# Expert tiles that gather their rows by a slot table, rows returned in the order of node and choice, and unread products in the gate stages

## The chip, the cores and the metric

The kernel runs on one core of a Trainium2 chip. The metric is the device time of one execution in microseconds (us), lower is better. Three runs of the kernel before took 2328.54, 2306.24 and 2328.37 us, median 2328.37. The profiled execution is a run of its own.

## The reference

A node matrix `x` (3125 nodes, 256 features, float32) goes through four residual blocks; each reads the layer norm of x and adds its result to x:

```python
x = x + gnn0(layernorm(x), edge_weight, ..., src, dst)     # sum over edges, two products, leaky relu
x = x + ffn0(layernorm(x), ...)     # 32 experts, hidden 64, the best one of each node
x = x + gnn1(layernorm(x), edge_attr_8, ...)               # attention over the edges, 8 heads
x = x + ffn1(layernorm(x), ...)     # 8 experts, hidden 1024, the best two, weighted by a softmax

# ffn0: idx = argmax(x @ router_w.T + router_b);  out = relu(relu(x @ W1[idx] + b1[idx]) @ W2[idx] + b2[idx])
# ffn1: scores = x @ Wg.T + bg;  p, idx = softmax(top2(scores))
#       out = sum over the two of p * (relu(x @ W1[e].T + b1[e]) @ W2[e].T + b2[e])
```

The change touches the two mixture-of-experts blocks, named `m0` (ffn0) and `m1` (ffn1).

## The kernel before, in words

Nodes are tiled as NT = 25 tiles of P = 125 rows. `moe` runs for m0 and for m1, each time five stages with a barrier between them (each is one `nc.Block`):

1. `gate_scores` (names m0g, m1g). DVE normalises a node tile into one of 4 slots `hs`, PE turns it (two transposes), ACT copies it to `hT`, PE makes the scores with the gate's weights, DVE adds the bias. POOL copies each normalised tile into `s.h`, which stays in SBUF. SP meanwhile writes zeros over the whole of `x_dram` (7.3 MB for m0, 8.4 MB for m1).
2. `choose` (m0c, m1c). DVE finds each node's best (or best two) experts in a chain of single steps, each of which waits for the last (`link`); two pairs of PE products rank the nodes within an expert; the result is `m.place`, for each node and choice the slot in a list sorted by expert, padded to whole expert tiles, and `m.expert`, the expert of each tile.
3. `expert_tiles` (m0e; 56 tiles of 128 slots) or `split_expert_tiles` (m1e; 32 tiles of 256 slots, SUB = 2 pieces of 128). POOL first scatters the rows of `s.h` into `x_dram` by `m.place`, 25 indirect DMAs for m0 and 50 for m1, and SP waits for all of them (`sent`) before it loads a row. Then each tile: SP loads rows and the expert's weights, PE turns the rows, two products with a bias and relu between them, and ACT stores the result to `y_dram`. In m1e each float32 operand is split into two parts, with three PE products for one: ACT makes the first part, DVE the rest. PE's order per tile there is `turns(q+2)`, then `up(b)` of tile q+1 and `down(b)` of tile q in turn.
4. `gather_back` (m0b, m1b). POOL gathers the rows of `y_dram` by `m.place`, 25 or 50 indirect DMAs with a ring of 8 buffers, DVE adds each to x (m1: times its probability). m0b also takes row statistics and builds tables of the attention on DVE; m1b's SP stores x to the output after every 5 node tiles.

Between m0 and m1 the attention runs, with its own indirect gathers on POOL (L1795). Before m0 lies the first graph block. The change touches neither.

The loop helper `stages` issues parts of several tiles in turn: a part with lead 2 works two tiles ahead of a part with lead 0. Semaphore counts carry credits: `free(q)` is met when the buffer of tile q is free, `done(q)` when tile q is made.

Of the kernel before, what the change touches and what calls it, by code (L numbers as in the profile page):

```python
# [27 lines left out]
ds = bass.ds  # L28
# [769 lines left out]

FIRST_SPARE, SPARE = 96, 128 - P
# [36 lines left out]
def moe(nc, t, s, m, out=None):  # L836
# [3 lines left out]
    with ExitStack() as c:  # L840
# [5 lines left out]
        m.x_dram = nc.dram_tensor(f"{m.name}_x_dram", (rows + SPARE * m.top * NT, D), F32, kind="Internal").ap()  # L846
        m.y_dram = nc.dram_tensor(f"{m.name}_y_dram", (rows + SPARE * m.top * NT, D), F32, kind="Internal").ap()
        gate_scores(nc, t, s, m)
        choose(nc, s, m)
        if m.wide:  # L850
            split_expert_tiles(nc, t, s, m)
        else:
            expert_tiles(nc, t, s, m)
        gather_back(nc, t, s, m, out)


def gate_scores(nc, t, s, m):

    EX = m.experts
    with ExitStack() as c:  # L860
# [6 lines left out]
        loaded, zeroed, h_in, h_kept, carry, turned, copied, scored, kept = (  # L867
            sem(nm) for nm in ("ld", "z", "h", "hk", "ca", "tr", "cp", "sc", "kp"))
        scale_link, var_ok, std_ok = (sem(nm) for nm in ("sl", "vr", "sd"))
        block = c.enter_context(nc.Block())  # L870
        flat = m.x_dram[0:m.tiles * m.rows, :].rearrange("x f -> (x f)")
        piece = s.zero.shape[1]
        whole = m.tiles * m.rows * D // 128
        flat = flat.rearrange("(p y) -> p y", p=128)
        cuts = [(a, min(a + piece, whole)) for a in range(0, whole, piece)]

        @block.sync
        def _(sp):
            sp.dma_start(gate[:, :, :], t[m.name + "_gate"].rearrange("(k p) e -> p k e", p=128)).then_inc(loaded, 16)
            sp.dma_start(bias[:, :], t[m.name + "_gate_b"].to_broadcast([P, EX])).then_inc(loaded, 16)  # L880
            for a, b in cuts:
                sp.dma_start(flat[:, a:b], s.zero[:, 0:b - a]).then_inc(zeroed, 16)
            spare = m.y_dram[m.tiles * m.rows:, :].rearrange("x f -> (x f)").rearrange("(p y) -> p y", p=128)
            sp.dma_start(spare, s.zero[:, 0:2 * SPARE * m.top * NT]).then_inc(zeroed, 16)
            sp.wait_ge(zeroed, 16 * (len(cuts) + 1))

        @block.tensor
        def _(pe):
            def turns(q, k, loop):
                pe.wait_ge(h_in, done(q, RING))  # L890
# [6 lines left out]
            def scores(q, k, loop):  # L897
                pe.wait_ge(copied, done(q, RING))
                pe.wait_ge(kept, free(q))
                for kc in range(KC):  # L900
                    last = nc.tensor.matmul(s.bank[RING + k][0:P, 0:EX], h_t[:, k, kc, 0:P], gate[:, kc, :],
                                            start=(kc == 0), stop=(kc == KC - 1))
# [3 lines left out]
            pe.sem_inc(scored, RING)  # L906
            pe.wait_ge(loaded, 32)
# [559 lines left out]
def gather_back(nc, t, s, m, out=None):  # L1467
# [3 lines left out]
    with ExitStack() as c:  # L1471
# [48 lines left out]
        def _(dve):  # L1520
# [58 lines left out]
            for i, (n, k) in enumerate(jobs):  # L1579
                if out is None:  # L1580
                    tables(n)
# [657 lines left out]
```

## Time and profile before

| | |
|---|---|
| profiled execution, whole | 2301.94 us |
| its span, first to last instruction | 2300.2 us |
| median of the three runs | 2328.37 us |
| TensorE, matmul busy | 1766.4 us (77%) |
| VectorE (DVE) busy | 1387.3 us (60%) |
| ScalarE (ACT) busy | 923.2 us (40%) |
| GpSimd (POOL) busy | 1111.4 us (48%) |
| mean granted TensorE clock | 0.88 of full |

No engine is busy throughout, so the shares don't say what bounds the kernel. The stages follow one another behind barriers, and each has to be read for itself: m0g begins at about 687 us of the span, m0c at 723, m0e at 756, m0b at 889; m1g at 1712, m1c at 1747, m1e at 1765, and m1b runs from 2230 to the end. In the views, PE is a matmul, PEld the load of its stationary operand, "SPq" and "ACTq" a DMA issued by SP or ACT, and a float32 matmul stands as two records.

### The profile page before, as it was taken

How to read it: one execution, taken by the hardware profiler on the slowest of the kernel's cores; microseconds unless marked ns; L12 is line 12 of the kernel's file. 1: busy time of each engine (PE TensorE's matmuls, PEld its weight loads, DVE VectorE, ACT ScalarE, POOL GpSimd, SP SyncE). 2: the span in 40 equal slices, each digit the busy share in tenths (PEclk: the TensorE clock that was granted, in tenths of full speed). 3: DMA queues.
4: the chain of work that ended last, by engine and by line, in shares of the span. 5: the costliest groups of instructions: out<-in, count | busy, mean ns of one | idle time of the engine just before them, and what ended most of it. 6: DMA issues, size and time to landing. Idle time of an engine off the chain costs nothing. (4 is left out here: it accounts for less than half of the span.)

```text
span 2300.2 us, 38682 instructions
## 1 busy us (share of the span) xinstructions
PE 1766.4 (77%) x9408; PEld 1336.4 (58%) x9408; DVE 1387.3 (60%) x2810; ACT 923.2 (40%) x2696; POOL 1111.4 (48%) x1169
## 2 busy tenths in 40 slices
PE   5299997677676284588999999999973099999970
PEld 3155443233365152357778777777753099999970
DVE  6255332223395245437888888888763088888853
ACT  0200000000021020146777777777521089899950
POOL 5776777777072404117777777777303600000016
PEclk9996999788895597798999999999985599999985
DMA  9993543333202496237777777777332376666635
GB/s 371 403 254 73 132 105 79 81 82 82 50 10 121 133 271 192 77 114 209 205 199 202 201 199 201 201 201 199 106 147 92 131 257 240 228 227 226 226 108 149
DMA packets 174246, 390.16 MB, mean 170 GB/s; under 512 B 64951, under 2 KB 117704, under 8 KB 157503
## 3 DMA queue, kind: packets, MB, share of 16 engines
q1 hardware_dynamic: 88722, 180.05, 22.8%
q0 software_dynamic: 57824, 142.00, 21.8%
q10 hardware_dynamic: 27554, 66.40, 10.9%
q8 instruction: 62, 1.02, 0.2%
q14 instruction: 84, 0.69, 0.1%
HBM read 285.28 MB, written 103.06 MB: 169 GB/s over the span
## 5 line engine op out<-in xcount | busy, mean ns | idle before, releaser
L352 POOL DMA_INDIRECT adj_dram<-ga_row,ga_to x416 | 398.6, 958 | 155.6 <-issue 118.9
L632 PE MATMUL bank<-ga_adj,h 125*128 125x512 f32 (+1 forms) x700 | 291.8, 567 | 85.8 <-issue 85.5
L522 DVE TENSOR_TENSOR sideT<-sideT,bank 128x512 f32<-128x512 f32 (+1 forms) x196 | 119.1, 620 | 269.6 <-PE bank L632 269.6
L1829 PE MATMUL bank<-af_wv,af_hot 128*125 128x264 f32 x928 | 255.3, 398 | 20.9 <-issue 14.7
L632 PEld LDWEIGHTS bank<-ga_adj,h 125*128 125x128 f32 x700 | 130.6, 197 | 238.2 <-issue 237.7
L1515 POOL DMA_INDIRECT m1b_back<-m_y_dram,m_place x50 | 48.3, 965 | 416.3 <-PEq L1471 401.3
L771 ACT ACTIVATE gc_low<-gc_emb 125x512 f32<-125x512 f32 x25 | 15.8, 630 | 555.3 <-DVE gc_emb L706 555.3
L1329 PE MATMUL bank<-m1e_xT,m1e_w 128*128 128x256 f32 x1536 | 230.4, 288 | 6.0 <-DVE m1e_xT L1442 5.9
L1348 PE MATMUL bank<-m1e_w,m1e_hid 128*128 128x256 f32 x1536 | 224.9, 283 | 0.0
L1795 POOL DMA_INDIRECT x<-kv_dram,step_src x180 | 187.2, 1040 | 54.9 <-issue 54.2
L1329 PEld LDWEIGHTS bank<-m1e_xT,m1e_w 128*128 128x128 f32 x1536 | 204.6, 195 | 6.7 <-DVE m1e_xT L1442 6.3
L1795 POOL DMA_INDIRECT h<-kv_dram,step_src x170 | 177.9, 1046 | 51.8 <-issue 51.5
L1348 PEld LDWEIGHTS bank<-m1e_w,m1e_hid 128*128 128x128 f32 x1536 | 202.3, 192 | 0.0
L1829 PEld LDWEIGHTS bank<-af_wv,af_hot 128*125 128x125 f32 x928 | 158.4, 188 | 64.2 <-issue 39.1
L1817 PE MATMUL bank<-at_q,af_hotT 125*128 x928 | 173.1, 310 | 8.6 <-DVE af_prod L1997 5.3
L2005 DVE TENSOR_REDUCE af_dots<-af_prod 128x16 f32<-128x512 f32 x232 | 158.9, 685 | 6.1
L1902 ACT ACTIVATE af_away<-col,step_dst 128x125 f32<-128x125 f32 x464 | 159.8, 394 | 2.7 <-PEq L1617 2.7
L1837 PE MATMUL bank<-at_acc,ident 125*125 x464 | 141.8, 386 | 0.0
L1375 ACT ACTIVATE zero<-bank,m1e_w2raw 128x256 f32<-128x256 f32 x256 | 124.8, 487 | 39.8 <-PE bank L1329 17.2
L1817 PEld LDWEIGHTS bank<-at_q,af_hotT 125*128 125x128 f32 x928 | 129.6, 196 | 11.6 <-issue 11.4
L1417 DVE TENSOR_TENSOR m1e_w<-h,m1e_w 128x512 fp32r<-128x512 f32 x128 | 88.0, 689 | 79.9 <-ACT m1e_w L1385 74.9
L1431 DVE TENSOR_TENSOR m1e_hid<-zero,m1e_hid 128x256 fp32r<-128x256 f32 x256 | 108.1, 422 | 46.3 <-ACT m1e_hid L1375 45.9
(353 smaller groups left out, 3531.9 us busy)
## 6 DMA issues: line engine op xcount, KB each, us to landing
adj_dram<-zero SPq DMA_DIRECT2D x25, 1562.5 KB, 17.0
ga_adj<-adj_dram ACTq DMA_DIRECT2D x25, 1367.2 KB
m1e_w2raw<-in_m_w SPq DMA_DIRECT2D x32, 1028.0 KB, 7.2
h<-in_m_w SPq DMA_DIRECT2D x32, 1024.0 KB, 5.4
m_x_dram<-zero SPq DMA_DIRECT2D x9, 1562.5 KB, 12.9
m0e_w<-in_m_w SPq DMA_DIRECT2D x56, 192.5 KB, 3.5
h<-m_x_dram SPq DMA_DIRECT2D x32, 256.0 KB, 6.9
m_y_dram<-zero ACTq DMA_DIRECT2D x32, 256.0 KB, 2.3
```

The source lines that it names most:

```text
L352: pool.indirect_dma_start(s.adj_dram, bass.IndirectOffsetOnAxis(to[:, b:b + 1], 0), total[:, b:b + 1], None).then_inc(landed[k], 16)
L522: v.tensor_tensor(here, here, bank, ALU.add).then_inc(added, 1)
L632: last = nc.tensor.matmul(s.bank[u % BANKS][:, 0:b - a], stat, adj[0:rows, j % SLOTS_A, a:b], start=(j == lo), stop=(j == hi - 1))
L1329: last = nc.tensor.matmul(ps, w1[wi][:, sl, kc, b // BP, b % BP * 128:(b % BP + 1) * 128], x_t[xi][:, sl, kc, :], start=(kc == 0 and i == ...
L1348: last = nc.tensor.matmul(s.bank[6 + sl][:, i * D:(i + 1) * D], hid_s[hi][:, sl, b, i * 128:(i + 1) * 128], w2[wi][:, sl, b // BP, b % BP ...
L1375: ins = nc.scalar.activation(to, s.bank[2 + b % HBANKS][:, 0:R], ACT.Relu, bias=w2_raw[:, k % SLOTS, W2 - HB + b:W2 - HB + b + 1])
L1795: pool.indirect_dma_start(rows[q % RR][:, g, :], None, s.kv_dram, bass.IndirectOffsetOnAxis(s.step_src[:, q * G + g:q * G + g + 1], 0)).th ...
L1817: last = nc.tensor.matmul(s.bank[2 + q % 2][:, g * D:(g + 1) * D], hot_t[:, q % HT, g * TE:(g + 1) * TE], of_tile[:, part * D:(part + 1) * D],
L1829: nc.tensor.matmul(s.bank[6 + q % 2][0:P, 0:AD], hot[:, q % HR, g, :], wv[:, q % WV, g, :, :].rearrange("p h e -> p (h e)"), start=(g == 0 ...
L1837: nc.tensor.matmul(s.bank[6 + q % 2][0:P, 0:AD], s.ident[0:P, 0:P], s.acc[:, ds(node * AD, AD)], start=False, stop=True).then_inc(summed, 1)
L1902: ins = nc.scalar.activation(away[:, q % 2, g, :], s.col[:, 0:P], ACT.Abs, scale=-1.0, bias=s.step_dst[:, q * G + g:q * G + g + 1])
L2005: v.tensor_reduce(dots[:, j % 2, k:k + G * NH], prod[:, q % 2, :, :].rearrange("p g (h e) -> p (g h) e", h=NH), AX.X, ALU.add).then_inc(re ...
```

## The change

**Gate stages.** `x_dram` and its zeros go, and so does POOL's copy into `s.h`. SP stores each normalised tile to `h_dram` (two DMAs, 112 and 13 rows), and DVE's `takes` waits for the store of the slot's last tile. PE computes products of 128x512 bfloat16 ones into a bank that nobody reads: 10 at the start and one ahead of each tile's transposes.

**Choice.** From `m.place` the kernel builds the inverse, a slot table: for each slot the node (`slot_node`), and for m1 also the row 2 * node + choice (`slot_place`). The place is split into `high` (tile of 128) and `low`; for each node tile ACT makes a one-hot of `low` (`Abs`, then one `Relu` over 5 node tiles), DVE a one-hot of `high` times the node's number, and PE sums their products in bank 4. This is done in 5 pieces of 5 node tiles for m0 and in 10 for m1, each engine two pieces ahead at most.

**Expert tiles.** POOL gathers each tile's rows straight from `h_dram` by `slot_node`: 56 indirect DMAs in m0e and 64 in m1e, within the stage. In m1e ACT's stores go, and POOL scatters each result by `slot_place` into `back_dram` (64 indirect DMAs), where a node's two results are neighbours. m0e has the unread products as well (10 + 56), and two banks in place of four for its hidden values.

**End.** For m1 `return_rows` replaces `gather_back`: SP loads `back_dram` in 5 plain pieces (2 DMAs each), DVE adds two rows per node tile, ACT stores.

```diff
@@ gate_scores
+def keep_awake(nc, s, m, bank, times=1):
+    for _ in range(times):
+        nc.tensor.matmul(s.bank[bank][:, :], m.warm[:, 0:128], m.warm[:, :], start=True, stop=True)
...
-            for a, b in cuts:
-                sp.dma_start(flat[:, a:b], s.zero[:, 0:b - a]).then_inc(zeroed, 16)
...
+            def stores(q, k, loop):
+                sp.wait_ge(h_in, done(q, RING))
+                for a, b in split_rows():
+                    sp.dma_start(m.h_dram[ds(q * P + a, b - a), :], h_slot[a:b, k, :]).then_inc(stored[k], 16)
...
             def turns(q, k, loop):
+                keep_awake(nc, s, m, 7)
...
+            keep_awake(nc, s, m, 7, 10)
             pe.wait_ge(loaded, 32)
...
-                dve.wait_ge(h_kept, free(q))
+                dve.wait_ge(stored[k], (loop + 1) * 32)
@@ choose, DVE
+            for i, (k, n0) in enumerate(pieces):
+                if i >= SLOTS:
+                    dve.wait_ge(put, i - SLOTS + 1)
+                for n in range(GN):
+                    ins = v.scalar_tensor_tensor(out=of_slot[:, i % SLOTS, n, :, :],
+                                                 in0=s.col[0:P, 0:TS].unsqueeze(1).broadcast_to([P, V, TS]),
+                                                 scalar=high[:, k, n0 + n:n0 + n + 1],
+                                                 in1=vals[:, k, n0 + n, :].to_broadcast([P, V, TS]),
+                                                 op0=ALU.is_equal, op1=ALU.mult)
+                ins.then_inc(slots_ok, 1)
@@ choose, ACT
+                for n in range(GN):
+                    ins = nc.scalar.activation(apart[:, i % SLOTS, n, :], s.col[0:P, :], ACT.Abs,
+                                               bias=low[:, k, n0 + n:n0 + n + 1], scale=-1.0)
...
+                nc.scalar.activation(place_hot[:, i % SLOTS, :, :], apart[:, i % SLOTS, :, :], ACT.Relu, bias=1.0, scale=-1.0
+                                     ).then_inc(place_ok, 1)
@@ choose, PE
+                    last = nc.tensor.matmul(s.bank[4][:, 0:V * TS], place_hot[:, i % SLOTS, n, :],
+                                            of_slot[:, i % SLOTS, n, :, :].rearrange("p v t -> p (v t)"),
+                                            start=(i == 0 and n == 0), stop=(i == len(pieces) - 1 and n == GN - 1))
@@ expert_tiles, POOL
-                    pool.indirect_dma_start(m.x_dram, bass.IndirectOffsetOnAxis(m.place[:, k, n:n + 1], 0),
-                                            s.h_mem[:, n * D:(n + 1) * D], None).then_inc(sent, 16)
+            for q in range(T):
+                if q >= m.ring:
+                    pool.wait_ge(turned, done(q - m.ring))
+                pool.indirect_dma_start(x_in[:, q % m.ring, :], None, m.h_dram,
+                                        bass.IndirectOffsetOnAxis(m.slot_node[:, q:q + 1], 0)
+                                        ).then_inc(x_ok[q % m.ring], 16)
@@ split_expert_tiles, POOL
+            def gathers(q):
+                if q >= RING:
+                    pool.wait_ge(turned, done(q - RING, RING))
...
+            def returns(q):
+                pool.wait_ge(y_ok, done(q, RING))
+                if q > 0:
+                    pool.wait_ge(stored, q * SUB * 16)
+                    pool.sem_inc(returned, 1)
...
+            for q in range(T + RING + 2):
+                if q < T:
+                    gathers(q)
+                if q >= RING + 2:
+                    returns(q - RING - 2)
+            pool.wait_ge(stored, T * SUB * 16)
@@ split_expert_tiles, SP and DVE
-            sp.wait_ge(sent, 16 * NT * m.top)
-            stages(sp, T, [(2, row_loads), (1, first), (0, second)])
+            stages(sp, T, [(1, first), (0, second)])
...
-                dve.wait_ge(stored[k % SLOTS], turn(k, loop) * 16)
+                dve.wait_ge(returned, free(q))
@@ return_rows
+                    sp.dma_start(both[a:b, i * GT:(i + 1) * GT, :, :].rearrange("p n k f -> p n (k f)"),
+                                 come[a:b, i * GT:(i + 1) * GT, :]).then_inc(landed[i], 16)
...
+                nc.vector.scalar_tensor_tensor(out=x, in0=both[:, n, 1, :], scalar=m.prob[:, 1, n:n + 1],
+                                               in1=x, op0=ALU.mult, op1=ALU.add).then_inc(added, 1)
```

PE in m0g, before: per node tile two transposes of `m0g_hs` and the score products.

```order
L893 MATMUL bank<-ident,m0g_hs 128x125 x2
L901 MATMUL bank<-m0g_gate,m0g_hT 125x32 x2
L890 REGISTER_ALU
L893 MATMUL bank<-ident,m0g_hs 128x125 x2
L901 MATMUL bank<-m0g_gate,m0g_hT 125x32 x2
```

The same place in the changed kernel:

```order
L868 MATMUL bank<-m_warm 128x512
L914 REGISTER_ALU
L917 MATMUL bank<-ident,m0g_hs 128x125 x2
L925 MATMUL bank<-m0g_gate,m0g_hT 125x32 x2
L868 MATMUL bank<-m_warm 128x512
```

One unread product of 512 columns stands ahead of each tile's transposes.

ACT from the end of m0g to m0e, in the changed kernel; before, nothing stood between `m0g_hT` and m0e's first relu.

```order
L964 COPY m0g_hT<-bank 128x2x125
L874 UNCONDITIONAL_BRANCH
L1144 UNCONDITIONAL_BRANCH
L1154 ACTIVATE m0c_apart<-col,m0c_low 125x128 x5
L1160 ACTIVATE m0c_placehot<-m0c_apart 125x640
L1154 ACTIVATE m0c_apart<-col,m0c_low 125x128 x5
L1160 ACTIVATE m0c_placehot<-m0c_apart 125x640
```

Of these pairs m0c has five and m1c ten; PE's 25 products (50 in m1c) follow them.

POOL from the end of m1c to the end of the program, before:

```order
L1004 AFFINE_SELECT m1c_before<-m1c_all 125x125
L958 UNCONDITIONAL_BRANCH
L1275 UNCONDITIONAL_BRANCH
L1280 DMA m_x_dram<-h,m_place 8342x256 x50
L1241 UNCONDITIONAL_BRANCH
L1510 UNCONDITIONAL_BRANCH
L1515 DMA m1b_back<-m_y_dram,m_place 128x256 x50
```

And its first rows in m1e of the changed kernel (`h` is the memory of the row buffers, `zero` that of the results):

```order
L1358 DMA h<-m_h_dram,m_slotnode 128x256 x14
L1369 DMA m_back_dram<-zero,m_slotplace 6506x256 x2
L1358 DMA h<-m_h_dram,m_slotnode 128x256 x2
L1369 DMA m_back_dram<-zero,m_slotplace 6506x256 x2
L1358 DMA h<-m_h_dram,m_slotnode 128x256 x2
```

The 50 scatters ahead of the tiles and the 50 gathers behind them are gone; 128 indirect DMAs stand among the tiles, up to the last tiles' returns.

## Rows read from the trace of the kernel before

**Rows 1.** Windows: stretch, its length, busy us (instructions) by engine, clock, DMA share, GB/s

```profile
691.00:722.60 31.60, 30.26 (x150) 29.32 (x150) 14.98 (x50) 9.23 (x25) 10.00 (x25) 0.50 0.50 207
...
825.00:840.00 15.00, 13.61 (x74) 8.61 (x72) 7.15 (x18) 3.11 (x10) 0.00 (x0) 1.00 0.94 276
...
1715.00:1746.00 31.00, 29.71 (x150) 29.08 (x150) 14.39 (x49) 9.24 (x25) 10.01 (x25) 0.50 0.62 256
...
2000.00:2220.00 220.00, 220.00 (x1842) 220.00 (x1841) 185.45 (x347) 196.79 (x440) 0.00 (x0) 1.00 0.61 210
```

**Rows 2.** Timeline of m0g, PE's score products four tiles apart: start, us, what

```profile
700.16 0.89 PE L901 MATMUL bank<-m0g_gate,m0g_hT 128*125 128x32 f32 x4
...
705.20 0.89 PE L901 MATMUL bank<-m0g_gate,m0g_hT 128*125 128x32 f32 x4
```

**Rows 3.** Timeline from the end of m0c to the first tile of m0e

```profile
750.82 0.18 DVE L1071 CAST m_place<-m0c_placef 125x25 int32<-125x25 f32 x1
...
755.34 0.18 DVE L1077 CAST m_expert<-m0c_whose 1x56 int32<-1x56 f32 x1
...
756.76 1.05 POOL L1148 DMA_INDIRECT m_x_dram<-h,m_place  x1 [31.34 <-POOLq L958]
...
787.20 0.96 POOL L1148 DMA_INDIRECT m_x_dram<-h,m_place  x1 [0.30 <-issue]
...
792.54 1.09 PE L1158 MATMUL bank<-ident,m0e_x 128*128 128x128 f32 x4 [56.62 <-DMA m0e_x<-m_x_dram]
```

**Rows 4.** Timeline of m0e: two tiles of PE in a row, and the last result

```profile
797.13 0.65 PE L1169 MATMUL bank<-m0e_xT,m0e_w 128*64 128x128 f32 x4
...
798.56 0.65 PE L1169 MATMUL bank<-m0e_xT,m0e_w 128*64 128x128 f32 x4
...
886.37 0.43 DVE L1220 TENSOR_SCALAR m0e_y<-bank 128x256 f32<-128x256 f32 x1 [0.48 <-PE bank L1180]
```

**Rows 5.** Timeline from the end of m1c to the first products of m1e

```profile
1764.15 0.17 DVE L1077 CAST m_expert<-m1c_whose 1x32 int32<-1x32 f32 x1
1765.52 1.04 POOL L1280 DMA_INDIRECT m_x_dram<-h,m_place  x1 [17.08 <-POOLq L958]
...
1832.33 0.36 SPq L1288 DMA_DIRECT2D h<-in_m_w  x1
...
1841.25 9.00 PE L1329 MATMUL bank<-m1e_xT,m1e_w 128*128 128x256 f32 x48 [5.91 <-DVE m1e_xT L1442]
```

**Rows 6.** Timeline of the end: last result of m1e, first and last steps of m1b

```profile
2226.25 0.69 DVE L1448 TENSOR_TENSOR zero<-bank,zero 128x512 f32<-128x512 f32 x1 [3.75 <-PE bank L1348]
2230.30 0.99 POOL L1515 DMA_INDIRECT m1b_back<-m_y_dram,m_place  x1 [401.32 <-PEq L1471]
...
2233.22 0.48 DVE L1589 SCALAR_TENSOR_TENSOR x<-m1b_back,m_prob,x 125x256 f32<-125x256 f32 x1 [6.28 <-DMA m1b_back<-m_y_dram,m_place]
...
2295.35 0.48 DVE L1589 SCALAR_TENSOR_TENSOR x<-m1b_back,m_prob,x 125x256 f32<-125x256 f32 x1 [0.89 <-DMA m1b_back<-m_y_dram,m_place]
```

**Rows 7.** Timeline of m1e, PE in steady state

```profile
2209.49 0.88 PE L1348 MATMUL bank<-m1e_w,m1e_hid 128*128 128x256 f32 x6
...
2210.21 0.88 PE L1329 MATMUL bank<-m1e_xT,m1e_w 128*128 128x256 f32 x6
```

**Rows 8.** DMA issues: what, queue, count, us to landing

```profile
m_x_dram<-h,m_place POOLq DMA_INDIRECT x75, 2.4
```

**Rows 9.** Timeline, ACT instructions of the forms that the slot table needs

```profile
677.44 0.63 ACT L771 ACTIVATE gc_low<-gc_emb 125x512 f32<-125x512 f32 x1 [1.54 <-DVE gc_emb L706]
...
1200.91 0.41 ACT L1910 ACTIVATE af_hot<-af_away 128x250 f32<-128x250 f32 x1
...
1203.12 0.68 ACT L1902 ACTIVATE af_away<-col,step_dst 128x125 f32<-128x125 f32 x2
```

**Rows 10.** Attention, by source line: duration ns min/median/max, first and last start

```profile
L1795 POOL DMA_INDIRECT x<-kv_dram,step_src x180: 942/946/1623, 1024.0 to 1635.1; - x180
...
L1997 DVE TENSOR_TENSOR af_prod<-x,bank x90: 659/679/689, 1028.9 to 1640.2; 128x512 f32<-128x512 f32 x90
```

More of the change, by code:

```diff
@@ L796 @@
 RING = 4
+ROUND = 1.5 * 2.0 ** 23
 FIRST_SPARE, SPARE = 96, 128 - P
@@ L866, in gate_scores @@
         h_t = sb("hT", [128, RING, KC, 128])
-        loaded, zeroed, h_in, h_kept, carry, turned, copied, scored, kept = (
-            sem(nm) for nm in ("ld", "z", "h", "hk", "ca", "tr", "cp", "sc", "kp"))
-        scale_link, var_ok, std_ok = (sem(nm) for nm in ("sl", "vr", "sd"))
+        loaded, placed, h_in, turned, copied, scored, kept = (
+            sem(nm) for nm in ("ld", "pl", "h", "tr", "cp", "sc", "kp"))
+        stored = [sem(f"st{k}") for k in range(RING)]
+        scale_link, var_ok, std_ok, warm_ok = (sem(nm) for nm in ("sl", "vr", "sd", "wm"))
         block = c.enter_context(nc.Block())
[L871 to L875, printed above, removed]
         @block.sync
@@ L983, in choose @@
         gap = sb("gap", [P, NT])
+        TS, V, GN = m.tiles * m.sub, m.top, 5
+        pieces = [(k, n) for k in range(m.top) for n in range(0, NT, GN)]
+        node_no = sb("nodeno", [P, NT])
+        vals = sb("vals", [P, m.top, NT, V])
+        high, low = (sb(nm, [P, m.top, NT]) for nm in ("high", "low"))
+        apart = sb("apart", [P, SLOTS, GN, 128])
+        place_hot = sb("placehot", [P, SLOTS, GN, 128])
+        of_slot = sb("ofslot", [P, SLOTS, GN, V, TS])
+        unused = sb("unused", [128, 2, TS])
+        none = sb("none", [128, V, TS])
+        split_ok, apart_ok, place_ok, slots_ok, put = (sem(nm) for nm in ("sp", "ap", "ph", "sl", "pu"))
         made, link_s, chosen, ranked, gap_ok, exp_ok = (sem(nm) for nm in ("md", "lk", "ch", "rk", "gp", "ex"))
@@ L1077, in _ @@
             link(v.tensor_copy(m.expert[:, :], whose[:, :]))
+            dve.wait_ge(put, len(pieces))
+            taken = s.bank[4][:, 0:V * TS].rearrange("p (v t) -> p v t", v=V)
+            for i in range(V):
+                ins = v.scalar_tensor_tensor(out=none[:, i, :], in0=taken[:, i, :], scalar=0.0, in1=unused[:, i, :],
+                                             op0=ALU.is_equal, op1=ALU.mult)
+            link(ins)
+            for i, table in enumerate((m.slot_node, m.slot_place)[0:V]):
+                ins = v.scalar_tensor_tensor(out=table[:, :], in0=taken[:, i, :], scalar=-1.0, in1=none[:, i, :],
+                                             op0=ALU.add, op1=ALU.add)
+            link(ins)
         @block.scalar
@@ L1098, in expert_tiles @@
     HR = HP + 1
-    PAIR = 2
-    HBANKS = 4
+    HBANKS = 2
     with ExitStack() as c:
@@ L1456, in _ @@
             dve.sem_inc(w2_ok, SLOTS * NP)
-            for k in range(SLOTS):
-                dve.sem_inc(stored[k], 16)
+            dve.sem_inc(returned, SLOTS)
             order = []
@@ L1486, in _ @@
         def _(sp):
-            if out is not None:
-                rows = out.rearrange("(n p) f -> p n f", p=P)
-                for n in range(0, NT, GT):
-                    sp.wait_ge(added, (n + GT) * m.top)
-                    for a, b in split_rows():
-                        sp.dma_start(rows[a:b, n:n + GT], s.x[a:b, n * D:(n + GT) * D]
-                                     .rearrange("p (n f) -> p n f", f=D)).then_inc(stored, 16)
-                sp.wait_ge(stored, NT // GT * 32)
-                return
             sp.dma_start(s.zero[:, 0:KC * 3 * D].rearrange("p (k f) -> p k f", k=KC),
```

202 lines of the change are left out of this document (121 added, 81 removed).

## The prediction

> **What bounds the kernel now.** I read the windows first, stage by stage, then the timeline at the borders of the stages, since the barriers make the span a plain sum: what a stage or a border loses, the whole loses.
>
> The gate stages are PE's: in m0g and m1g PE works nearly all of the time (30.26 of 31.60 us, 29.71 of 31.00), at a granted clock of 0.50 [rows 1]. Four node tiles take 705.20 - 700.16 = 5.04 us, 1.26 us each, six PE records in each [rows 2]. The border into m0e costs most of what follows: m0c ends at 755.52, POOL scatters 25 times, (787.20 - 756.76) / 24 = 1.27 us apart, and PE turns the first tile only at 792.54, 37.0 us after m0c's end, with PE, ACT and DVE idle [rows 3]. In m0e two tiles follow each other in 1.43 us where nothing is late, but the 56 tiles take 886.80 - 792.54 = 94.3 us, 1.68 each [rows 4]; the difference is the DMAs, whose share there is 0.94 [rows 1]. The border into m1e is the same with 50 scatters: 1841.25 - 1764.32 = 76.9 us [rows 5]. m1e itself is PE's without a gap (220.00 of 220.00 us, DVE at 84%, ACT at 89%) [rows 1]. From the last result at 2226.94 to the span's end at 2300.2 it is 73.3 us, nearly all of it POOL's 50 gathers; after the last addition (2295.83) only 4.4 us remain [rows 6].
>
> **The change, part by part.**
>
> *Gates.* One unread product per tile. The nearest row is m1e's: six products of 256 columns in 2210.21 - 2209.49 = 0.72 us, 0.12 each at the full clock [rows 7]. So 512 columns cost 0.24 us at the full clock and 0.48 at half. If the clock goes up, the six records shrink from 1.26 us to between the half of it, 0.63, and 6/8 of m0e's 1.43 for eight wider records, 1.07 [rows 4]; with the product 0.87 to 1.31. The new wait is DVE's, on the store of the slot four tiles back; behind it on DVE stand the bias additions. A store costs two issues on SP at 0.36 [rows 5] and a landing of some 2.4 [rows 8], with DVE's step 0.4: 3.6 us per four tiles, 0.9 each, so the wait is covered at today's pace and only caps the gain. I take 1.13 per tile, -3 us for each gate stage; bounds -8 and +1. The ten products at the start lie under the load of the gate's weights. POOL's copies and the zeros were hidden and give nothing.
>
> In the Trainium skill (TensorE: Matmul & The Clock Gate, Part 1) sustained matmul activity releases the throttle. Here PE was busy 96% of m0g and the clock stayed at 0.50 [rows 1], so the row limits that rule: by the rule the changed gates run at the full clock and the sum is the one I take, by the row that is open, and the first rival below has it.
>
> *Slot tables.* The splitting is four short linked steps, about 1.1 us after the place. Then ACT's piece: two `Abs` in 0.68 us, so five in some 1.6; the `Relu` of 640 columns from 0.41 for 250 and 0.63 for 512, 0.74 [rows 9]; 2.35 us a piece. PE's piece is ten records, at 0.21 each (1.26 / 6 at half clock) 2.1 us [rows 2]; in m1c, with 128 columns for 32, up to 3.0. DVE's five steps a piece are about 0.2 each and hidden. m0c: place at 751.0, split 751.9, third piece summed at 761.1; that frees DVE's fifth piece, behind which the expert steps are queued (4.5 us, 751.0 to 755.5 [rows 3]): 1.1 + 4.5 + 0.5 for the table itself, end at 767.2 for 755.52: +12 us (bounds +10, +16). m1c: place at 1763.0, ten pieces 1764.1 + 23.5, last sums 2.5, table 0.7: 1790.8 to 1791.5 for 1764.32, +27 us (+25 to +34 if PE sets the pace). Its expert steps are covered by the pieces.
>
> *Border into m0e.* POOL starts 1.24 us after the stage's end [rows 3], a gather lands 2233.22 - 2230.30 = 2.9 us after its issue [rows 6], so rows are there after 4.2 us; eleven unread products from about 1 us on end after 5.3 us at half clock, less as it rises. First transposes after 5.5 us for 37.0: -31.5 us.
>
> *m0e.* PE's 1.43 + 0.24 = 1.67 us per tile, 93.5 us; POOL's gathers, 1.27 apart and eight tiles ahead, keep up. The product stands ahead of the wait for rows, so where rows are late it costs nothing, and before they were late for much the same time. I take +1 us; lower bound -1, upper +13 (all 56 products on top of today's 94.3).
>
> *Border into m1e.* What is left is the way of the first weights: SP's load at 1832.33, first product 8.9 us later [rows 5]. The load no longer waits for scatters and goes out some 1.5 us after the stage's end; rows (two gathers, 1.2 + 1.3 + 2.9 = 5.4) are earlier. 10.4 for 76.9: -66.5 us.
>
> *m1e.* Four indirect DMAs per tile on POOL, 5.1 us of a tile's 12.0 ((2226.25 - 1841.25) / 32 [rows 5, 6]); `turned` of four tiles back is long met, and DVE waits for a return one tile old. PE stays the bound: 0.
>
> *End.* Two returns behind the last result: 0.2 + 1.3, landing 2.4 [rows 8], then 0.9 for the barrier: SP loads at 2231.7. Data runs at 276 / 0.94 = 294 GB/s when the DMAs are full [rows 1]: the first piece of 1.28 MB lands after 4.4 + 2.4, at 2238.5. DVE then needs 25 x 2 x 0.51 = 25.5 us (0.48 and the wait for itself [rows 6]), more than the 21.8 us for all 6.4 MB. 2264.0 + 4.4 = 2268.4 for 2300.2. With the output's 3.2 MB on the same DMAs the loads would end later, up to 2275. I take -31 us; bounds -34, -24.
>
> **Sum:** -6 + 12 - 31.5 + 1 + 27 - 66.5 + 0 - 31 = -95 us. Against the profiled execution's own 2301.94 that is 2207 us. Two of the three runs stand 26 us above it and one 4 above; if the changed kernel has runs of both kinds, its median lies between 2207 and 2233. I give 2220, the middle.
>
> **The rivals.**
>
> *The clock stays at 0.50 in the gates.* For it: the row above, PE busy and the clock low, with the score products and transposes still there. Against: m0e, with wider products among its transposes, has 1.00 [rows 1]. Each tile then costs 1.26 + 0.48: +12 us per gate instead of -3, the sum is -65, 2237 on the profile's level and 2250 on mine.
>
> *The tiles slow down.* In m0e the DMAs are the limit already [rows 1] and in m1e DVE and ACT have under 2 us per tile to spare; gathers that land late or steal DVE's time would show. Against it: attention's DVE products take 659 to 689 ns with gathers beside them, so DVE is not held [rows 10]. Priced at 1 us per tile of m1e and m0e's upper bound: 2220 + 32 + 12 = 2264.
>
> *Slower than before: POOL cannot keep up in m1e.* The returns stand behind gathers in one queue, and DVE's result waits for the return of the tile before last; behind that wait stand DVE's `rest` steps, and PE waits for those. Four issues and a landing are 5.1 + 2.9 = 8.0 us of 12.0 now. It decides when an indirect DMA takes (12.0 - 2.9) / 4 = 2.3 us; to eat the 95 us it must be (15.0 - 2.9) / 4 = 3.0 us. At 3.2 us a tile takes 15.7 and the time is 2220 + 118 = 2338. The longest of the attention's is 1.62 us, the median 0.95 [rows 10].
>
> The Trainium skill (DMA: Bandwidth & Descriptors, SWDGE vs HWDGE) has a rule for it: POOL writes descriptors into SBUF, and DVE locks it out of SBUF in its two-port mode, which DMAs issued from SP or ACT don't suffer. The 1.62 us may be this; by the rule with that row every issue costs 0.7 more, 4 x 1.9 + 2.9 = 10.6 us, still under a tile, and the time would be as forecast.
>
> *The end brings less.* If loads and stores at the end share the DMAs badly, 7 us are missing; that is inside the range.
>
> **How the numbers follow.** The forecast (gates a little faster, both borders gone, tiles as before) has 0.68; the clock rival 0.16; slower tiles 0.12; slower than before 0.03; the rest 0.01. The range goes from 2188 (all lower bounds, on the profile's level) to 2262 (the clock rival on the level of the slow pair of runs). The forecast's own span is 2190 to 2245. A change of about 1% is what a measurement of this kernel can tell from none: faster by more than that 0.95, within it 0.02, slower 0.03.
>
> **What would show it.** In the changed profile: clock near 1.0 and about 1.1 us per tile in m0g and m1g; slot tables of 15 and 28 us behind the place, ACT and PE alternating without long gaps; first transposes of m0e 5 to 6 us after its table, first product of m1e 10 us after its own; m0e 1.67 us per tile; m1e 12.0 us per tile with PE full; some 41 us from the last result to the end, with DVE the bound. The prediction is wrong if the gates stay at 0.50, if PE waits in m1e for DVE's `rest` steps or rows, or if DVE waits for pieces at the end.

## The result, and the profile after

The changed kernel takes 2219.53 us, median of four executions (2212.44 to 2221.48), against 2328.45 us for the kernel before (2306.24 to 2355.78): ratio 0.956, 95% interval 0.949 to 0.963. Ratios and intervals, here and below, leave out executions over 1.5% above the fastest of the same kernel (2355.78 here); medians leave out none. The profiled execution took 2219.59 us, with a span of 2217.9. The kernel before spreads over 50 us and more, for a reason that the experiments find; the stage sums below are made between the two profiled executions, which are 82.3 us apart. The mean granted clock rose from 0.88 to 0.91, matmul time from 1766.4 to 1807.9 us.

Because of the barriers the span is again a plain sum. Stages by their timelines, in us, with the forecast's term and, for later, the last experiment:

| stage | before | after | difference | forecast | last kernel |
|---|---|---|---|---|---|
| up to m0g | 686.8 | 687.2 | +0.4 | 0 | 681.9 |
| m0g | 36.7 | 34.9 | -1.8 | -3 | 34.1 |
| m0c | 32.0 | 45.1 | +13.1 | +12 | 45.3 |
| border into m0e | 37.0 | 5.7 | -31.4 | -31.5 | 5.4 |
| m0e | 94.3 | 93.8 | -0.5 | +1 | 89.1 |
| m0b, attention | 825.0 | 826.2 | +1.3 | 0 | 828.2 |
| m1g | 35.2 | 38.2 | +3.0 | -3 | 33.5 |
| m1c | 17.3 | 42.3 | +25.0 | +27 | 43.4 |
| border into m1e | 76.9 | 13.2 | -63.8 | -66.5 | 13.2 |
| m1e | 385.7 | 385.3 | -0.4 | 0 | 385.7 |
| end | 73.3 | 46.2 | -27.1 | -31 | 46.5 |

Windows of TensorE in the changed kernel (length, PE busy and records, granted clock, DMA share, GB/s), the answer to [rows 1]: m0g, m0e, the first 8 us of m1g, the rest of m1g, and m1e:

```profile
692.00:719.00 27.00, 24.28 (x174) 1.00 0.38 113
775.00:850.00 75.00, 74.65 (x405) 1.00 0.94 289
1693.00:1701.00 8.00, 6.93 (x44) 1.00 0.28 80
1706.00:1730.00 24.00, 23.77 (x113) 0.50 0.30 91
2000.00:2160.00 160.00, 160.00 (x1341) 1.00 0.59 211
```

m0g has the full clock now. m1g loses it after some 13 us, with PE busy 6.93 of the 8.00 us shown from the time before. The timeline of PE in m1g at that moment:

```profile
1703.16 0.38 PE L868 MATMUL bank<-m_warm 128*128 128x512 bf16 x1
...
1704.38 0.38 PE L868 MATMUL bank<-m_warm 128*128 128x512 bf16 x1
...
1705.89 0.59 PE L868 MATMUL bank<-m_warm 128*128 128x512 bf16 x1
...
1707.40 0.59 PE L868 MATMUL bank<-m_warm 128*128 128x512 bf16 x1
```

A tile takes 1.22 us at the full clock and 1.51 at half; before it took 1.26 at half, without an unread product [rows 2].

Timeline of the first slot table, in place of the end of m0c in [rows 3]; ScalarE gives a piece each 2.23 us, and fifty PE records at half clock follow it:

```profile
750.98 0.18 DVE L1105 CAST m_place<-m0c_placef 125x25 int32<-125x25 f32 x1
...
753.52 0.74 ACT L1160 ACTIVATE m0c_placehot<-m0c_apart 125x640 f32<-125x640 f32 x1
754.17 1.55 ACT L1154 ACTIVATE m0c_apart<-col,m0c_low 125x128 f32<-125x128 f32 x5
...
754.31 11.30 PE L1174 MATMUL bank<-m0c_ofslot,m0c_placehot 125*128 125x56 f32 x50 [18.22 <-ACT m0c_placehot L1160]
755.75 0.74 ACT L1160 ACTIVATE m0c_placehot<-m0c_apart 125x640 f32<-125x640 f32 x1
...
766.90 0.22 DVE L1140 SCALAR_TENSOR_TENSOR m_slotnode<-bank,m0c_none 128x56 int32<-128x56 f32 x1
```

Timeline of the border into m0e, and one tile of m0e, which answer to [rows 3] and [rows 4]: the ten unread products run until 772.97 and so set the border, and a tile is 802.85 - 801.21 = 1.64 us:

```profile
768.38 1.02 POOL L1224 DMA_INDIRECT m0e_x<-m_h_dram,m_slotnode  x1 [43.77 <-POOLq L974]
768.50 4.47 PE L868 MATMUL bank<-m_warm 128*128 128x512 bf16 x10 [2.89 <-DVE m0e_hid L1300]
...
772.77 0.63 PE L1235 MATMUL bank<-ident,m0e_x 128*128 128x128 f32 x2
...
801.21 0.38 PE L868 MATMUL bank<-m_warm 128*128 128x512 bf16 x1
...
802.85 0.38 PE L868 MATMUL bank<-m_warm 128*128 128x512 bf16 x1
```

The border into m1e, in place of [rows 5]. Tile 0's two gathers go out at 1774.38 and 1775.68, and PE gets its rows at 1782.58; the rows of tile 1, whose transposes stand ahead of tile 0's products, at 1785.62:

```profile
1774.38 0.98 POOL L1358 DMA_INDIRECT h<-m_h_dram,m_slotnode  x1 [41.26 <-POOLq L974]
1774.97 1.81 SPq L1385 DMA_DIRECT2D h<-in_m_w  x2
1775.68 0.96 POOL L1358 DMA_INDIRECT h<-m_h_dram,m_slotnode  x1 [0.31 <-issue]
...
1782.58 1.11 PE L1406 MATMUL bank<-ident,h 128*128 128x128 f32 x4 [10.22 <-DMA h<-m_h_dram,m_slotnode]
...
1785.62 1.12 PE L1406 MATMUL bank<-ident,h 128*128 128x128 f32 x4 [1.93 <-DMA h<-m_h_dram,m_slotnode]
...
1786.39 3.98 PE L1421 MATMUL bank<-m1e_xT,m1e_w 128*128 128x256 f32 x17
```

The end, in place of [rows 6]: the last result, the last tile's two returns, SP's first load behind the barrier, and VectorE's first addition of the first, second and last piece:

```profile
2171.00 0.69 DVE L1534 TENSOR_TENSOR zero<-bank,zero 128x512 f32<-128x512 f32 x1 [3.74 <-PE bank L1440]
2172.53 0.97 POOL L1369 DMA_INDIRECT m_back_dram<-zero,m_slotplace  x1 [2.21 <-DMA m_back_dram<-zero,m_slotplace]
2173.80 0.97 POOL L1369 DMA_INDIRECT m_back_dram<-zero,m_slotplace  x1 [0.30 <-issue]
2178.81 2.25 SPq L1568 DMA_DIRECT2D m1r_both<-m_back_dram  x4
...
2186.87 0.48 DVE L1576 SCALAR_TENSOR_TENSOR x<-m1r_both,m_prob,x 125x256 f32<-125x256 f32 x1 [15.18 <-DMA m1r_both<-m_back_dram]
...
2192.40 0.48 DVE L1576 SCALAR_TENSOR_TENSOR x<-m1r_both,m_prob,x 125x256 f32<-125x256 f32 x1 [0.87 <-DMA m1r_both<-m_back_dram]
...
2208.81 0.48 DVE L1576 SCALAR_TENSOR_TENSOR x<-m1r_both,m_prob,x 125x256 f32<-125x256 f32 x1 [0.89 <-DMA m1r_both<-m_back_dram]
```

From last result to last return landed and barrier it is 7.1 us. Then a piece comes every (2208.81 - 2186.87) / 4 = 5.5 us, and VectorE, which needs 4.7 for one, waits for each.

### The profile page after: what moved, and what is told of

The parts are those of the page before. It is cut to its first block and busy times, and to the rows that moved or that the text cites. A ratio compares the mean times of both kernels' runs of the same rounds, so it can differ in the third digit from the quotient of the medians.

```text
span 2217.9 us, 39416 instructions
## 1 busy us (share of the span) xinstructions
PE 1807.9 (82%) x9682; PEld 1359.1 (61%) x9694; DVE 1409.0 (64%) x2906; ACT 957.4 (43%) x2786; POOL 1164.2 (52%) x1184
## 3 DMA queue, kind: packets, MB, share of 16 engines
q10 hardware_dynamic: 22120, 61.21, 10.5%
## 5 line engine op out<-in xcount | busy, mean ns | idle before, releaser
L1369 POOL DMA_INDIRECT m_back_dram<-zero,m_slotplace x64 | 63.7, 996 | 239.0 <-DVE zero L1534 220.1
L2036 ACT COPY at_acc<-bank 125x264 f32 x232 | 88.1, 380 | 113.2 <-PE bank L1943 94.7
```

## The experiments

**The kernel before once more.** No edit.

> The kernel before, unchanged. Its profiled execution took 2301.9 us, but its median over four runs is 2328 us, and the stage sums are made against the profiled one. If the 26 us sit in a stage that the change rewrites (the row stores at the borders, the tiles of m1e), a profile of about 2328 shows it there and the change is worth more than the sum of -82 us that the two traces give. If they sit in the first expert layer's or attention's unchanged code, they have nothing to do with the change. Expected: 2305 to 2330 us; stage lengths within 1 us of the first profile wherever the program is alike.

Measured: 2296.5 to 2358.3 us in ten executions, ratio 0.9997 (0.992 to 1.007); the profiled one took 2296.5. Its stages agree with the first profile within 0.7 us each, but its span up to m0g is 682.1 us for 686.8. So a difference of 5 us there is no effect of any edit. The mean clock goes with the time: 0.882 at 2295 us of span, 0.872 at 2313, 0.864 at 2328, 0.853 at 2356.

**No unread products.**

```diff
 def keep_awake(nc, s, m, bank, times=1):
-    for _ in range(times):
-        nc.tensor.matmul(s.bank[bank][:, :], m.warm[:, 0:128], m.warm[:, :], start=True, stop=True)
+    pass
```

> The changed kernel with every product that nobody reads taken out; nothing else differs, the result is the same. Theory A (they buy the clock in the first gate stage and cost time in the second): the first gate stage goes back to a granted clock of 0.50 and from 34.9 to about 36.7 us (+2), the second from 38.2 to about 35.2 (-3), the border of m0e, which 4.5 us of them set, loses 0 to 2 us, the tiles of m0e stay at 1.65 us each. Sum -3 to +1: about 2217 us. Theory B (they hold the clock in m0e too): without them the tiles of m0e run at a lower clock and their 94 us grow by 10 us or more: 2230 us or above. Theory C (they are the main gain of the change): above 2250 us.

Measured: 2270.2 us (2267.1 to 2274.2), 51 more than the changed kernel's median; against the kernel before, ratio 0.984 (0.975 to 0.994). Theory A priced the gates rightly where the clock was low (m0g 36.2 us) and is wrong on m0e: 148.8 us for 93.8. Theory B holds, and so does Theory C, which put the time above 2250 us: of the 82.3 us between the two profiled executions, 47.5 hang on the unread products. Windows of m0g and of 140 us of m0e in this kernel, and one tile:

```profile
692.00:719.00 27.00, 25.73 (x129) 0.50 0.34 101
775.00:915.00 140.00, 140.00 (x427) 0.50 0.59 166
```

```profile
800.16 0.63 PE L1235 MATMUL bank<-ident,m0e_x 128*128 128x128 f32 x2
...
802.78 0.64 PE L1235 MATMUL bank<-ident,m0e_x 128*128 128x128 f32 x2
```

A tile takes 2.62 us. PE is busy without a gap for 140 us, and the clock stays at 0.50. In the kernel before the same tiles ran at 1.00, with gaps in PE [rows 1, 4]: there the clock was 0.90 from 795 to 800 us, with PE busy 5.00 of 5.00 us, and 1.00 from then on. Why it rises there and not here, no run settles; here the rows come by gathers in place of loads, the hidden values have two banks in place of four, and 4.3 us lie ahead of the first tile in place of 37. m1g, at 0.50, took 35.4 us here, as long as in the kernel before, against 38.2 with its unread products.

**Only the narrow layer changed; only the wide layer changed.** The other layer runs the functions of the kernel before.

`moe_b` and what it calls are those functions. First the edit of the kernel with only m0 changed, then that of the other:

```diff
-        moe(nc, t, s, Moe("m1", E1, H1, 2, 256), out)
+        moe_b(nc, t, s, Moe("m1", E1, H1, 2, 256), out)
```

```diff
-            moe(nc, t, s, Moe("m0", E0, H0, 1, 128))
+            moe_b(nc, t, s, Moe("m0", E0, H0, 1, 128))
```

> The narrow layer m0 in the changed form (slot table, gathers, unread products), the wide layer m1 as before. If the stages add up, this is the kernel before with only m0's differences of the two traces: gate -1.8, choice +13.1, border -31.4, tiles -0.5, start +0.4: -20 us against the kernel before, ratio about 0.991. Rival: the two layers share something (the clock, the memory that the rows lie in), and the part is worth less than 12 or more than 28 us.

> The narrow layer m0 as before, the wide layer m1 in the changed form. If the stages add up, only m1's differences of the two traces: gate +3.0, choice +25.0, border -63.8, tiles -0.4, end -27.1: -63 us against the kernel before, ratio about 0.973. Whether the second gate stage loses the fast clock after 13 us again, at about 1706 to 1731 us of the span, is to be seen in its windows. Rival: the parts do not add up to the whole ratio of 0.956, and some of the 26 us by which the kernel before varies goes with one of them.

Measured: only m0 changed, 2282.5 us (2278.6 to 2283.1), the profiled one 2282.8, 19.1 less than the profiled kernel before, as the stages add up (ratio 0.988, 0.979 to 0.998). Only m1 changed: the profiled execution 2230.8, 71.2 less. Of the 8 us beyond the forecast, 4.7 are m1g, which kept its clock and took 33.4 us, and 3 are the span up to m0g. The window of m1g in it:

```profile
1711.00:1740.00 29.00, 25.44 (x177) 1.00 0.35 107
```

The four executions of the second kernel are at 2231, 2242, 2288 and 2289 us, those of the first within 4.5 us of each other. The spread goes with the old form of m0, not of m1.

**The kernel before with unread products in m0e alone.**

```diff
-    HBANKS = 4
+    HBANKS = 2
...
             def turns(q, k, loop):
+                keep_awake(nc, s, m, 4)
                 if k % PAIR == 0:
```

> The kernel before with one unread product of 512 columns ahead of each tile's transposes in the narrow layer's expert stage m0e (and two banks for the hidden block in place of four, which frees one for it); nothing else. Its executions have spread from 2297 to 2358 us. Without unread products the changed kernel ran the 48 tiles of m0e at a granted clock of 0.50 in 149 us instead of 94, 55 us more. Theory: in some executions the kernel before does the same in m0e, which is where its spread of 58 us is from, and the mean clock agrees: 0.852 x 2354 us is 18 us of full clock less than 0.882 x 2295, and 149 x 0.50 against 94 x 1.00 is 20 less. Then all executions of this kernel lie within 20 us of each other, at about 2295 to 2315 us, m0e 94 to 97 us. Rival: the spread is from elsewhere (attention, the gates), and executions near 2355 us remain.

Measured: ten executions between 2300.4 and 2304.1 us, beside thirteen of the kernel before between 2299.1 and 2360.2 (eight of them above 2355) on the same chip. The theory holds: one unread product per tile (and the two banks) takes the spread of 60 us away, and costs m0e 0.6 us (94.8 for 94.3). The two banks alone are not what does it in the changed kernel, which has them and stayed at 0.50 without the products; here the two were not tried apart. (m0e has 56 tiles, not 48.) That m0e is at 0.50 in the long executions is inferred from the mean clock; none of them left a trace.

**Which of m0e's unread products matter.** First the ten at the start without those of the tiles, then the reverse.

```diff
             def turns(q, k, loop):
-                keep_awake(nc, s, m, 4)
```

```diff
             pe.wait_ge(ones_ok, 1)
-            keep_awake(nc, s, m, 4, 10)
```

> The changed kernel with the ten unread products at the start of m0e, and without the one ahead of each tile. Theory A (the ten lift the clock, and then the real work holds it, as it does in the kernel before once it is lifted): m0e stays at 1.65 us a tile or gains up to 0.2 us a tile, 84 to 94 us, run about 2210 to 2220 us. Theory B (the one per tile holds it): the clock falls back to 0.50 within m0e and the stage takes 100 to 149 us, the run 2226 to 2275.

> The changed kernel with one unread product ahead of each tile of m0e, and without the ten at the stage's start. Theory A (the ten are what lifts the clock): m0e starts at 0.50 and stays there for most of its tiles, 120 to 165 us, the run 2245 to 2290. Theory B (one per tile is enough to lift it, some tiles in): the clock rises within 10 to 20 us, the border is 1 to 2 us shorter, and the run is 2217 to 2232.

Measured, ten at the start only: 2204.4, 2204.7, 2207.1, and 2261.0 and 2272.2 us. The profiled one is the 2261.0, and has the fall in it. Timeline of PE there, then the window of the stretch after (in the 10 us before it the clock was 1.00):

```profile
778.73 0.70 PE L1256 MATMUL bank<-m0e_w,m0e_hid 65*128 65x256 f32 x2
780.56 0.44 PE L1234 MATMUL bank<-ident,m0e_x 128*128 128x128 f32 x2 [1.14 <-DMA m0e_x<-m_h_dram,m_slotnode]
780.93 1.12 PE L1245 MATMUL bank<-m0e_xT,m0e_w 128*64 128x128 f32 x4
```

```profile
780.00:907.00 127.00, 126.36 (x384) 0.50 0.59 165
```

One wait of 1.14 us for gathered rows, and behind it 0.50 to the stage's end, with PE full. Both theories hold, each in some executions: the ten lift the clock, and without the product per tile it is lost in some. That the wait is the cause is not shown. In the kernel with only m1 changed, whose m0e is the old one, PE waited for rows as long and longer, and the clock stayed at 1.00 to the stage's end; the window, and the longest wait in it:

```profile
795.00:883.00 88.00, 79.12 (x423) 1.00 0.86 259
868.88 0.44 PE L2029 MATMUL bank<-ident,m0e_x 128*128 128x128 f32 x2 [1.44 <-DMA m0e_x<-m_x_dram]
```

Where the clock held in this experiment, the executions are 12 to 15 us below the changed kernel's median, and below theory A's 2210 to 2220.

One per tile only: 2211.7, 2212.7, 2217.0 and 2287.6 us. In the profiled one (2212.7) the clock rose within m0e's first 10 us, so theory B holds there, though the three short executions lie at or below its 2217; the fourth is where A puts one whose m0e stays at 0.50. With both there is no such execution among the fifteen of the kernels that have the new m0e and 512 columns.

**Two unread products per tile in m1g.**

```diff
-                keep_awake(nc, s, m, 7)
+                keep_awake(nc, s, m, 7, 2 if m.wide else 1)
```

> The changed kernel with two unread products per tile in the second gate stage m1g in place of one. There the clock fell to 0.50 after 13 us, and the stage took 38.2 us; with the same code the variant with only m1 changed kept 1.00 through it and took 33.4. Theory A (more unread work holds the clock): 1.00 through the stage, two unread products and the real ones take about 1.1 us a tile, and the stage 33 to 35 us: the run 3 to 5 us shorter than the changed kernel's 2219. Theory B (TensorE full of work is no protection, the fall comes from the work before it): clock 0.50 again, each tile 0.43 us longer, the stage up to 45 us, the run 5 to 8 us longer.

Measured: 2214.8 to 2217.5 us, m1g 33.8 us with the clock kept through it: theory A. With one product, m1g took 33.4 to 33.8 us in four of the seven profiled kernels that have it and 37.8 to 38.2 in three, so one profile alone doesn't settle that the second product is what kept it; that the four executions lie within 3 us of each other speaks for it. The share of time that PE is busy doesn't tell the two kinds apart. These are windows of m1g, from 4 to 12 us behind its start and then from 16 to 30, in two kernels whose m1g has one unread product per tile: first the one with ten at the start of m0e only, then the one without the ten:

```profile
1738.10:1746.10 8.00, 7.19 (x53) 1.00 0.37 112
1750.10:1764.10 14.00, 14.00 (x66) 0.50 0.33 102
```

```profile
1695.00:1703.00 8.00, 7.19 (x54) 1.00 0.37 112
1707.00:1721.00 14.00, 12.37 (x88) 1.00 0.37 112
```

**Output stores held until all rows are read.**

```diff
         def _(act):
+            for i in range(LN_PIECES):
+                act.wait_ge(landed[i], 32)
             for n in range(0, NT, GT):
```

> The changed kernel with ScalarE's stores of the output held until the last piece of returned rows has been read; read from the end stage alone. In the changed kernel the pieces of five nodes' rows land 5.5 us apart while VectorE needs 4.67 us for one. Theory A (loads and stores share the transfer engines, busy share 1.05): without stores beside them the loads come faster, 3.7 to 4.5 us apart (1.28 MB a piece of loads against 0.64 MB of stores that went beside it), VectorE becomes the bound, its last addition ends 4 to 6 us earlier, and the stores then take 9 us or more behind it, so that the end as a whole is 0 to 5 us longer. Theory B (the loads are slow by themselves, by their packets or their queue): still 5.5 us apart, and the end 8 us longer or more.

Measured (one execution, 2219.4 us; its other stages differ by their own): the end took 50.0 us, 3.8 longer. VectorE's first steps of the first and last piece:

```profile
2182.46 0.48 DVE L1576 SCALAR_TENSOR_TENSOR x<-m1r_both,m_prob,x 125x256 f32<-125x256 f32 x1 [14.84 <-DMA m1r_both<-m_back_dram]
...
2204.04 0.48 DVE L1576 SCALAR_TENSOR_TENSOR x<-m1r_both,m_prob,x 125x256 f32<-125x256 f32 x1 [0.17 <-DMA m1r_both<-m_back_dram]
```

21.6 us for four pieces, 5.4 apart, against 5.5 with the stores beside them. Theory A fails on the pitch: the loads are not slowed by the stores, which go beside them within 0.1 us a piece. They come at 1.28 MB / 5.4 us = 237 GB/s by themselves. Theory B names that right and its 8 us wrong: behind the last addition there are 8.9 us for 4.4, and the end as a whole is 3.8 longer.

**Rows before weights at the border of m1e.**

```diff
             def first(q, k, loop):
                 e = sp.value_load(m.expert[0:1, ds(q, 1)], min_val=0, max_val=m.experts - 1)
+                if isinstance(q, int) and q == 0:
+                    for r in range(2):
+                        sp.wait_ge(x_ok[r], 16 * SUB)
                 sp.wait_ge(w1_ok, (q + 1) * NP)
```

> The changed kernel with the first load of weights of m1e held until the rows of tiles 0 and 1 have landed; read from the border alone. There the four gathers landed 6 to 7 us after their issue, with the weight loads beside them. Theory A (the weights' traffic delays them): each lands within 2.5 to 3.5 us, rows of tile 1 are there 3 to 4 us earlier than in the changed kernel (12.4 us after the end of the choice), and the weights and with them the first product are later by what they were held, 3 to 6 us in all. Theory B (indirect gathers of 128 rows are that slow by themselves at this place): they still land after 6 to 7 us, and the first product comes 10 us or more later than the 13.2 us after the choice's end.

Measured (one execution, as in the next experiment): theory A. What the view by source line says of the gathers' landing, in the changed kernel and then here, for all 64 of m1e:

```profile
DMA to landing us min/median/max: 2.8/6.0/7.4
```

```profile
DMA to landing us min/median/max: 2.8/3.1/6.4
```

and PE has the rows of tile 1 at 1778.02, 7.8 us after the choice's end where it was 12.4:

```profile
1778.02 1.11 PE L1409 MATMUL bank<-ident,h 128*128 128x128 f32 x4 [1.40 <-DMA h<-m_h_dram,m_slotnode]
```

The weights then come later: first product after 16.3 us for 13.2, and m1e itself is 3.8 us longer (389.1 against 385.3), of which ScalarE's wait for the second weights is a part. As an edit it loses. As a measurement it says that gathers issued beside the loads of the weights land twice as late; the other profiled kernels with this m1e have a median of 6.0 to 6.2 us. The later start moves gathers and loads against each other through the whole stage, so the 64 say so as well as the first four.

**GpSimd makes every second piece of the table.**

```diff
+            pool.wait_ge(split_ok, 1)
+            for i, (k, n0) in enumerate(pieces):
+                if i % 2 == 1:
+                    if i >= SLOTS:
+                        pool.wait_ge(put, i - SLOTS + 1)
+                    for n in range(GN):
+                        ins = pool.tensor_scalar(place_hot[:, i % SLOTS, n, :], s.col[0:P, :],
+                                                 low[:, k, n0 + n:n0 + n + 1], None, ALU.is_equal)
+                    ins.then_inc(pool_ok, 1)
```

> The changed kernel with every second piece of the one-hot places made by GpSimd in one comparison per tile of nodes (equal to the column number), in place of ScalarE's two operations; the tables come out the same. In m1c ScalarE set the pace with 2.23 us a piece for ten pieces, VectorE needs 1.40 to 1.57. Theory A (ScalarE is the only bound of the table, GpSimd takes 0.3 to 0.5 us for 125x128): m1c is 5 to 8 us shorter (34 to 37 us), m0c up to 3 us shorter, since half its products are at a clock of 0.50. Theory B (GpSimd's comparison is slow, 0.8 us or more each): a piece of it takes 4 us or more, and m1c stays within 2 us of 42.3 or gets longer.

Measured: m1c 46.7 us for 42.3, m0c 45.3, the same. The comparison takes a median of 657 ns in m1c, between the theories; theory B has the outcome. Timeline of one round:

```profile
1754.78 3.31 POOL L1046 TENSOR_SCALAR m1c_placehot<-col,m1c_low 125x128 f32<-125x128 f32 x5 [3.62 <-PE bank L1184]
...
1758.15 4.11 PE L1184 MATMUL bank<-m1c_ofslot,m1c_placehot 125*128 125x128 f32 x20 [2.27 <-POOL m1c_placehot L1046]
```

A piece costs 3.3 us on GpSimd, which may start only when PE has read its slot of the two; and PE waits 2.3 us for it. Its ten records take 2.05 us here, at half clock, for 1.38 at the full one; but over the pieces the granted clock was 0.76, for 0.79 in the changed kernel, so the loss is GpSimd's.

**The best of these together.** Two unread products per tile in m1g, and in m0e 256 columns for 512 ahead of each tile.

```diff
-                keep_awake(nc, s, m, 4)
+                keep_awake(nc, s, m, 4, cols=256)
```

> The changed kernel with two unread products per tile in the second gate stage (as in the run that kept its clock there) and, in m0e, the ten at the start kept and the one ahead of each tile cut from 512 to 256 columns. A tile of m0e took 1.65 us with 512 columns and about 1.45 without any while the clock was 1.00; with 256 it should take 1.55: m0e about 89 us in place of 94. Theory A (half the columns hold the clock through the gaps in which gathered rows are late): every execution at 2209 to 2213 us. Theory B (they do not): some executions at 2225 to 2280 us, as without them, where one gap of 1.1 us was followed by 0.50 for the rest of m0e.

Measured: 2206.6 us, six executions from 2204.6 to 2210.0; ratio to the kernel before 0.954 (0.948 to 0.960). Theory A, most executions a little below its 2209. Windows of m0e and m1g, and two tiles' unread products in m0e, 1.54 us apart:

```profile
770.00:850.00 80.00, 79.44 (x463) 1.00 0.94 293
1690.00:1710.00 20.00, 20.00 (x154) 1.00 0.36 109
```

```profile
802.09 0.28 PE L868 MATMUL bank<-m_warm 128*128 128x256 bf16 x1
...
803.63 0.27 PE L868 MATMUL bank<-m_warm 128*128 128x256 bf16 x1
```

m0e is 4.7 us shorter than in the changed kernel and m1g 4.7 (table above). The medians are 13 us apart, but 5 us of the profiled difference lie ahead of m0g, where nothing was edited, so 9 us is what the edits can claim at most: the 4.7 of m1g came in four profiled kernels without the second product too.

## Why the prediction was right, and where it was not

The forecast was 2220 us and the time is 2219.5. The sum under it gave 2207 on the profile's level, though, and the profiled execution took 2219.6: the sum was 12.7 us short. The other 13 us came from the step "its median lies between 2207 and 2233. I give 2220", and that step failed: the changed kernel has no two kinds of executions 26 us apart, its four lie within 9 us. Two errors of one size cancelled, so that the number came out is luck.

**Gates, -6, measured +1.2.** m0g was right in mechanism: clock 1.00, 1.1 to 1.2 us a tile. It gave 1.8 for 3 since the stage now waits 3.0 us at its end for the last stores to land, a wait not counted. m1g is the failed term: the first rival, the clock at 0.50 with the unread product on top, came true in m1g's second half (+3.0, not its +12), as in two of the six other profiled kernels with this m1g; in the rest the clock held and the stage took 33.4 to 33.8 us. With two products per tile the stage is at -1.5 and -1.7 against before.

**m0e, +1, measured -0.5.** The size was right and the reasoning was not. I priced the unread products as work added at a clock taken for granted. The runs show 55 us under that number: without all of them the gathers' form of m0e runs at 0.50 throughout. The rule of the Trainium skill that the prediction weighed (TensorE: Matmul & The Clock Gate, Part 1: sustained matmul activity releases the throttle) is contradicted by m0e's 140.00 of 140.00 us busy at 0.50. I had held the question open for the gates alone, where m0e was the dear place.

**Slot tables, +12 and +27, measured +13.1 and +25.0.** ScalarE's piece, 2.35 in the forecast, is 2.29 to 2.31 by its rows (1.55 and 0.74), overlapping to 2.23. In m0c it was 16.0 us from the place to the end, for the 16.2 of the forecast; what was missed lies ahead of the place, 0.65 us of it GpSimd's added iotas, and 1.0 the products that rank the nodes, which took 2.7 us for 1.7 at a lower clock. m1c was 2 us shorter: ten pieces took 22.4 us for 23.5, and PE's last records 1.4 for 2.5, at the full clock.

**Border into m0e, -31.5, measured -31.4.** Right step by step; the unread products set it, as forecast.

**Border into m1e, -66.5, measured -63.8.** The term "rows (two gathers, 1.2 + 1.3 + 2.9 = 5.4) are earlier" failed: they land after 6 to 7 us beside the first weights, and after about 3 when the weights are held. And PE's order puts the transposes of tile 1 ahead of the products of tile 0, so it is tile 1's rows, 12.4 us after the choice, that the first product waited for; I had counted tile 0's.

**m1e, 0, measured -0.4.** Right: 160.00 of 160.00 us, 12.0 us a tile. The mechanism of the slower rival, POOL's time per issue, would have had to reach 2.3 us; the longest of the 64 gathers is 1.30. (The case worked out beside it, 4 x 1.9 + 2.9, is 10.5 and not 10.6 us, which changes nothing.)

**End, -31, measured -27.1.** Two terms. From last result to first load it is 7.1 us for 4.8: the first return went out 0.8 us after the result for 0.2, since it waited for the returns of the tile before, and from the second return's issue to the load it was 5.0 us for 3.3. And "DVE then needs 25.5 us, more than the 21.8 us for all 6.4 MB" is wrong: 21.8 came from the 294 GB/s of other transfers, the loads make 233 to 237, and VectorE waits for every piece: the first is there after 8.1 us for 6.8, and the additions take 26.6 us for 25.5. The reserve I had named, output stores on the same DMAs, is not the cause, by the run with the stores held. Whether packet size or the single queue is, stays open.

**Level.** The 26 us between the profiled kernel before and its median, which the prediction carried as a level of the chip, belong to the old m0e. With unread products in it, the kernel before has 3.7 us of spread and a median of 2303.1. So by medians the change is worth 109 us: 82 to 84 by the stages, and the rest because m0e always has its clock.

## What to carry to other kernels

A change that takes idle time out of a kernel can leave a stage at half clock: the changed kernel without its unread products has all the gathers and tables, and its profiled execution gains 35 us on that of the kernel before, in place of 82. Look at the granted clock of every stage after such a change, and at the spread of the executions: two groups tens of us apart with different mean clocks point to a stage that sometimes misses the full clock. The idle time before a stage's first product ends with the last operand that the engine's program asks for ahead of it, here the rows of tile 1, and not with the first.

## What was not expected of the hardware

- TensorE at 0.50 with no idle time at all for 140 us, while the same tiles with one product of 512 columns more per tile ran at 1.00; with 256 columns too, in six executions.
- A wait of 1.14 us in m0e, and 0.50 for the 127 us after it; in another kernel a wait of 1.44 us, and 1.00 to the stage's end. In m1g two kernels had PE busy 7.19 of the same 8.00 us at 1.00, and then one fell to 0.50 and the other didn't. In the changed kernel it stayed at 0.50 there with PE busy 23.77 of 24.00 us.
- Indirect gathers that land in 6.0 us (median) beside weight loads of 1 MB and in 3.1 when the first of those are held.
- Rows of 2 KB pairs read at 233 to 237 GB/s with the DMA engines' share at 1.06, whether or not 3.2 MB of stores run beside them (342 GB/s together).
- A GpSimd comparison of 125x128 took 657 ns, against 347 for VectorE's two-step operation of the same size.
